# The last three batches of a decoder kernel: matmuls, gelus and one norm in another order, on three more PSUM banks

### What is the reference?

```python
h = shift_token(x)                      # the second 64 columns come from the token before
mu = h.mean(-1, keepdims=True)
var = h.var(-1, keepdims=True)
h = (h - mu) / jnp.sqrt(var + 1e-05) * lg + lb
h = h @ w1 + b1                         # 128 -> 2 x 341
a, g = jnp.split(h, 2, axis=-1)
h = a * jax.nn.gelu(g, approximate=False)
x = x + h @ w2 + b2
...
x = _layernorm(x_before + x)            # out: (8, 256, 128) float32
```

### What was edited?

TensorE's tail does the up matmuls of batch 13 first and the transposes of batch 14 behind the first of them. ScalarE's tail does the gelus of batch 13 under a first load of the Gelu table, then goes back to the Ln and Exp table for two roots, then to Gelu. The norm of batch 14 moves from VectorE to GpSimd's `norm_hidden`. Batch 15's up matmuls get three banks of their own (A, B and D) instead of waiting for the banks of batch 14.

```diff
-    UP, MISC = sh.bank[0:3], sh.bank[3]
-    DOWN = MISC, UP[0]
+    UP, MISC = (sh.bank[0:3], [place[name] for name in "ABD"]), sh.bank[3]
+    DOWN = MISC, UP[0][0]
...
-            if 0 <= b - 5 < TAIL:
+            if 0 <= b - 5 < V - 1:
                 norm_hidden(b - 5)
...
             else:
-                eng.wait_ge(tail_gelu_done, j + 1)
-                eng.wait_ge(tail_gated_done, j + 1)
+                wait_bank(eng, emptied_of=[(("ug1", "up2", "up1")[j], TAIL - 1)])
...
-                    mm = eng.matmul(UP[j][0:HIDS[j], k * T:k * T + T], weights.w1S[L - 1][:, e, a:a + HIDS[j]],
+                    mm = eng.matmul(UP[v - TAIL][j][0:HIDS[j], k * T:k * T + T], weights.w1S[L - 1][:, e, a:a + HIDS[j]],
...
             project_out(15)
-            tail_transposes(14)
             up_gate(13, 0)
             tail_shift()
             up_hidden(13, 0)
+            tail_transposes(14)
             up_gate(13, 1)
+            up_gate(13, 2)
+            up_hidden(13, 1)
+            up_hidden(13, 2)
             tail_up(14, 0)
             tail_up(14, 1)
             tail_up(14, 2)
+            down(13)
             tail_transposes(15)
-            up_gate(13, 2)
-            up_hidden(13, 1)
-            up_hidden(13, 2)
-            down(13)
             tail_up(15, 0)
...
         def tail():                      # ScalarE
+            gelu(13, 0)
+            evac_shift()
             tail_high(14)
-            evac_shift()
+            gelu(13, 1)
+            gelu(13, 2)
+            roots(15)
             last_roots(11)
-            roots(15)
-            gelu(13, 0)
-            gelu(13, 1)
-            tail_high(15)
-            gelu(13, 2)
             tail_gelu(14, 0)
             tail_gelu(14, 1)
             tail_gelu(14, 2)
+            tail_high(15)
             tail_gelu(15, 0)
...
         def tail():                      # VectorE
             last_statistics(11)
             residual(15)
-            tail_norm(14)
+            gated(13, 0)
             statistics(15)
             tail_low(14)
-            last_scale(11)
-            tail_norm(15)
-            gated(13, 0)
-            tail_low(15)
             gated(13, 1)
             gated(13, 2)
+            tail_norm(15)
+            last_scale(11)
+            tail_low(15)
+            tail_gated(14, 0)
             add_output(13)
-            tail_gated(14, 0)
             tail_gated(14, 1)
```

More of the change, by code:

```diff
@@ L1803, in tail_gelu @@
             wait_bank(eng, emptied_of=[(f"up{j}", TAIL - 1)])
-            eng.activation(gate[0:HIDS[j], j, tail_cols(v)], UP[j][0:HIDS[j], 0:T], ACT.Gelu,
+            eng.activation(gate[0:HIDS[j], j, tail_cols(v)], UP[v - TAIL][j][0:HIDS[j], 0:T], ACT.Gelu,
                            bias=weights.b1[L - 1][0:HIDS[j], 3 + j:4 + j]).then_inc(tail_gelu_done, 1)
@@ L2079, in tail_gated @@
             eng.wait_ge(tail_gelu_done, n)
-            eng.scalar_tensor_tensor(out=hid[0:HIDS[j], j, tail_cols(v)], in0=UP[j][0:HIDS[j], T:2 * T],
+            eng.scalar_tensor_tensor(out=hid[0:HIDS[j], j, tail_cols(v)], in0=UP[v - TAIL][j][0:HIDS[j], T:2 * T],
                                      scalar=weights.b1[L - 1][0:HIDS[j], j:j + 1],
```

### What did one profiled run look like?

The page is one execution under the profiler, slowest core; times in us unless marked ns, Lnnn a source line. Parts: engine busy times, 40 slices in busy tenths (PEclk is TensorE's granted clock), DMA queues, the critical chain, the costliest instruction groups (busy, mean ns, idle before and its releaser), DMA issues. The chain is left out here.

```text
span 630.3 us, 18356 instructions
## 1 busy us (share of the span) xinstructions
PE 587.0 (93%) x6890; PEld 450.1 (71%) x6890; DVE 485.1 (77%) x978; ACT 477.4 (76%) x1037; POOL 321.8 (51%) x408
## 2 busy tenths in 40 slices
PE   4899999999999999888899999999999999999875
PEld 3667777776666666555678878888888888887764
DVE  2567777778888888857879888879778797777565
ACT  1277777777888888766788889798797987969542
POOL 4033444444222222118688899676766657766200
PEclk9989999999999999989999999999999999999988
DMA  6400000000000100001031112101111001111001
GB/s 177 128 2 2 2 2 3 3 1 3 1 3 1 53 1 2 3 1 27 24 83 32 32 32 54 32 7 27 32 32 32 18 16 32 31 32 32 22 18 33
DMA packets 21763, 16.74 MB, mean 27 GB/s; under 512 B 8827, under 2 KB 18861, under 8 KB 21677
## 3 DMA queue, kind: packets, MB, share of 16 engines
q1 hardware_dynamic: 21111, 15.31, 9.6%
q10 hardware_dynamic: 566, 0.26, 0.2%
HBM read 7.15 MB, written 1.05 MB: 13 GB/s over the span
## 5 line engine op out<-in xcount | busy, mean ns | idle before, releaser
L688 DVE TENSOR_REDUCE attn_negmax<-banks 128x4 f32<-128x1024 f32 (+1 forms) x128 | 136.8, 1085 | 23.5 <-PE banks L410 19.0
L598 ACT ACTIVATE attn_probs<-banks 128x1024 f32<-128x1024 f32 (+1 forms) x128 | 117.5, 918 | 17.8 <-PE banks L399 14.1
L299 POOL TENSOR_SCALAR_AFFINE_SELECT attn_probs<-attn_probs 128x512 f32<-128x512 f32 x64 | 40.8, 638 | 92.1 <-ACT attn_probs L598 92.1
L1370 PE MATMUL banks<-ffn_wqkvS,ffn_hT 128*128 128x512 f32 x288 | 80.2, 413 | 0.1
L1713 ACT ACTIVATE ffn_probs<-banks,ffn_negmax 128x128 f32<-128x128 f32 x256 | 73.1, 376 | 2.7 <-DVE ffn_negmax L1952 2.4
L288 POOL TENSOR_SCALAR x_all<-attn_y,attn_mv,attn_rstd 128x128 f32<-128x128 f32 x32 | 25.3, 799 | 90.4 <-ACT attn_rstd L616 77.6
L399 PE MATMUL banks<-attn_qm,attn_ks 32*128 32x256 f32 (+1 forms) x512 | 62.8, 322 | 5.0 <-ACT attn_probs L598 2.7
L458 PE MATMUL banks<-attn_probs,va 128*32 128x256 f32 (+1 forms) x1024 | 61.5, 358 | 3.4 <-issue 3.0
L388 PE MATMUL banks<-attn_ks,attn_qs 32*128 32x256 f32 (+1 forms) x512 | 63.4, 326 | 0.1
L399 PEld LDWEIGHTS banks<-attn_qm,attn_ks 32*128 32x128 f32 x512 | 38.8, 185 | 30.1 <-issue 14.0
L1244 POOL TENSOR_TENSOR ffn_q_sum<-ffn_by_cos,ffn_by_sin 128x512 f32<-128x512 f32 x32 | 40.9, 1278 | 35.3 <-DVE ffn_by_sin L1934 34.6
(11 more groups left out here) (209 smaller groups left out, 1555.3 us busy)
## 6 DMA issues: line engine op xcount, KB each, us to landing
ffn_v_back<-ffn_v SPq DMA_DIRECT2D x16, 260.0 KB, 3.3
ffn_v_back<-ffn_v SPq DMA_DIRECT2D x16, 130.0 KB, 3.3
ffn_wqkv<-in_L_ffn_wqkv_dram SPq DMA_DIRECT2D x2, 768.0 KB, 5.2
h<-h SPq DMA_DIRECT2D x15, 63.5 KB
ctx_all<-in_ctx_dram SPq DMA_DIRECT2D x1, 768.0 KB, 8.1
out_dram<-x_all SPq DMA_DIRECT2D x3, 256.0 KB, 2.3
x_all<-in_x_dram SPq DMA_DIRECT2D x1, 512.0 KB, 5.7
ffn_wo<-in_L_ffn_wo_dram SPq DMA_DIRECT2D x2, 256.0 KB
```

What stands on the lines that cost most here:

```text
L299: eng.affine_select(out=diagonal, in_=diagonal, compare_op=ALU.is_ge, fill=0.0, base=0, pattern=[[0, 4], [1, P]], channel_multiplier=-1).t ...
L598: eng.activation(probs[:, u, :, :, q0:T], sh.banks[1][:, :].rearrange("p (b a q) -> p b a q", b=2, a=2)[:, :, :, q0:T], ACT.Exp, scale=SM_ ...
L688: eng.tensor_reduce(negmax[:, m % 2, t, 8 * gp:8 * gp + 8] .rearrange("p (a c b) -> p c b a", c=2, b=2)[:, jp, :, :], sh.banks[2 * (u % 2) ...
L1370: mm = eng.matmul(out, hT[:, v % 2, f, t * P:t * P + P], weights.wqkvS[v // B][:, e, column:column + INNER], start=(i == 0), stop=(i == 2))
```

### What were the times without the change?

| | |
|---|---|
| time, median of 3 runs | 634.04 us (631.36 to 634.25) |
| the profiled execution | 632.1 us, span 630.3 us |
| PE (TensorE) busy | 587.0 us, 93% of the span |
| DVE (VectorE) busy | 485.1 us, 77% |
| ACT (ScalarE) busy | 477.4 us, 76% |
| POOL (GpSimd) busy | 321.8 us, 51% |

### What was predicted before the run?

After the last attention batch, a chain that changes engine often was taken as the bound. Gap 2.45 plus clock 1.6 gave 4.05 us, with a little later wait about 4.2: 634.0 - 4.2 = 629.8 us, range 627.4 to 632.4.

### Did it help?

Run time went down by 0.79%.

The kernel after takes 628.62 us (median of 5 runs, 627.24 to 629.98), against 634.04 us before (5 runs, 631.36 to 634.43). The ratio is 0.9921, with a 95% interval of 0.9899 to 0.9943: about 5 us faster.

The account below looks back on a forecast made before the run.

Parts of the forecast that it names:

- Batch 13's up matmuls fill the gap of 2.45 us in front of batch 14's transposes: TensorE after the last output projection: an up group of batch 13 and the shift matmuls fill the 2.45 us idle.
- GpSimd's norm takes some 3.3 us and is ready when TensorE asks: Batch 14's norm on idle GpSimd: some 3.3 us, ready near 604, about when TensorE asks for it.
- The slow clock goes too, worth up to 1.6 us: TensorE behind the gap: most of the 3.4 us at 0.54 clock should go, worth up to 1.6 us.
- Two more table loads of 1.28 us cost nothing: ScalarE's tail: two added loads of 1.28 us fall under batch 14's up and batch 13's down matmuls, costing nothing.
- The forecast's way to the other side: Clock falls elsewhere and 2.6 us of table loads undo the closed gap: 633.9 us; chance of within 0.5% was 0.32.
- A wait of some 1.2 us stays in front of batch 15's up matmuls: TensorE before batch 15's up matmuls: waits some 1.2 us for ScalarE and VectorE, against 1.22 us before.
- The sum, 2.45 + 1.6 us plus a little: Whole kernel: closed gap plus clock, 4.05 us, plus a little of the later wait, about 4.2 us saved.
- The clock term: TensorE's slow stretch behind the gap: up to 3.4 x 0.46 = 1.6 us gained at full clock.
- Batch 15's up matmuls near 614.5, the last table load near 617.5, the residual add of 14 near 620.5: Tail times forecast by following the chain, instead of 618.83, 621.71 and 624.61 before; nothing changes behind them.

### Why was the prediction right, and where a term was too small?

The prediction was 629.8 us (627.4 to 632.4), faster; measured were 628.62 us against 634.04 us, ratio 0.9921 (0.9899 to 0.9943). The direction and the range held. The reasons held in part, and the sum was too small: 4.2 us were forecast, and the traces show 5.53 us less from the start of the last output projection to the last store (27.30 us before, 21.77 us after).

**The main cause** of the 5.4 us in time is the order of TensorE's own list. Before, TensorE idled 2.45 us in front of the transposes of batch 14, with ready up matmuls of batch 13 behind them in its list. It idled 0.93 us in front of the down matmuls of batch 13, for a gating whose up matmuls stood behind those of batch 14. Both waits are gone. With the other parts of the change kept, putting the transposes of batch 14 back in front of the up matmuls of batch 13 made this tail 2.20 us longer (a gap of 1.96 us on TensorE), and putting batch 14's up matmuls back amid those of batch 13 made it 2.34 us longer (waits of 0.99 and 0.93 us). Batch 15's own banks gave 0.60 us and the norm on GpSimd instead of VectorE 0.43 us, each measured by taking that part away. The four add up to 5.57 us beside the 5.53 us measured, which is chance in part: each was taken from the new order, and none of the four traces has the slow clock of the kernel before in the tail. In the old order the norm's move alone took 1.32 us off the traced tail. In the timed ratios to before, the two runs with TensorE's order put back (0.9967 and 0.9957) have intervals that barely overlap with that of the kernel after (0.9921); those with the old banks (0.9937) and the old norm (0.9947) overlap widely, so these two prices rest on one trace each. The new lists of ScalarE and VectorE were not taken back in any run, so the price of TensorE's order is that beside these lists.

Point by point:

- *Batch 13's up matmuls fill the gap of 2.45 us in front of batch 14's transposes.* Right. TensorE is busy for all 7.16 us from the end of the output projection to the down matmuls of batch 13.
- *GpSimd's norm takes some 3.3 us and is ready when TensorE asks.* Right: it ran from 601.45 to 604.65, 3.20 us, and the transposes started at 604.83 without a wait for it. That it had to be GpSimd was worth little: back on VectorE, the norm cost 0.43 us.
- *The slow clock goes too, worth up to 1.6 us.* Right in direction, too large at the end of the kernel, and tied to the gap too simply. Before, the clock read 0.50, which is the 1.2 GHz level, from 605.5 to 608.9 (the microsecond from 608 on reads 0.54); the fall came one microsecond after the gap of 2.45 us had ended. With that gap filled by nine matmuls whose results nothing uses, in the kernel before, the clock stayed at 1.00 (2.4 GHz), the stretch shrank from 4.70 to 3.30 us, and the tail by 0.98 us; the rest ended in later waits. A gap of 1.96 us in the same place left the clock at 1.00 in two traces. But elsewhere in these kernels an idle stretch of 1.71 us, in the same code, had the clock fall in six traces and not in two, so the length of the gap does not settle it, and how often the kernel before has the slow clock in its tail is open. The Trainium skill ("TensorE: Matmul & The Clock Gate", "What's actually happening") says that the clock follows how busy TensorE has recently been and knows only two levels. On the levels the traces here agree, with 0.50 and 1.00.
- *Two more table loads of 1.28 us cost nothing.* Borne out by the trace after. It has four loads in the tail instead of two; those between the gelus of batches 13 and 14 run at 607.33 and 609.60, under TensorE's up and down matmuls. Batch 14's gelus behind them end at 612.09, and ScalarE then idles 1.01 us for the transposes of batch 15. The forecast's way to the other side, a loss through these loads, did not occur. No run took the loads away alone.
- *A wait of some 1.2 us stays in front of batch 15's up matmuls.* Right in size: 1.02 us, against 1.22 us before. But it is another wait. Before, these matmuls waited for VectorE to free their bank; now they have banks of their own and wait for the low half of batch 15, since its transposes stand behind the down matmuls of batch 13.
- *The sum, 2.45 + 1.6 us plus a little.* This is the step that failed. It added up to 4.2 us where 5.53 us were measured. It left out the wait of 0.93 us in front of the down matmuls of batch 13 (they waited for the last gating; it is gone). That wait belongs to the new order among the up matmuls, which the sum gave no price of its own, though undoing it costs 2.34 us. It also gave the three banks none, where 0.60 us was measured. The clock term was too high by 1.6 - 0.98 = 0.6 us, which hid a part of what was missing. From the end of the projection to batch 15's up matmuls, TensorE's idle time fell by 3.56 us and its busy time by 1.97 us.
- *Batch 15's up matmuls near 614.5, the last table load near 617.5, the residual add of 14 near 620.5.* They came at 614.08, 616.96 and 619.86, in an execution whose projection had started 0.78 us later than before. Set on the same start, each is 1.2 to 1.4 us earlier than forecast: the part the sum had missed.

What stays open: the timed ratios of five of the six experiments lie 0.001 to 0.003 above what their tail lengths alone would give, within their intervals but for the norm back on VectorE, which is just outside; that of the filled gap does not. The kernel before may have the slow clock in some executions and not in others; it was traced once.

### What carries over to other kernels?

Where an engine takes a written-out list strictly in order, look for each wait in its list, and ask what ready work stands behind it and whether the awaited result depends on work that stands too late in the same list. Here one move of each kind on TensorE gave 2.20 and 2.34 us of the tail, while the resources moved with them (an idle engine, three banks) gave 0.43 and 0.60 us in the new order. Such prices hold for the order in which they are taken: the same move of the norm in the old order was 1.32 us of the traced tail. When summing a new order, write down every wait of the old one: the one that was left out was 0.93 us. A stretch at the low clock is not worth its full loss of speed, since part of it hides other waits (1.40 us off the stretch, 0.98 us off the end).

### What did the runs show of the hardware that was not expected?

- **The same short idle stretch lowers the clock in one execution and not in another.** All eight kernels traced here share the code of the attention part. There TensorE idles 1.71 or 1.72 us before the same four matmuls. In six of the eight traces the clock read 0.50 for 3.4 to 6.8 us around or behind this stretch; in two it stayed at 1.00. First the kernel before, then the kernel before with the norm of batch 14 on GpSimd:

```profile
277.69 0.70 PE L399 MATMUL banks<-attn_qm,attn_ks 32*128 32x256 f32 x4 [1.71 <-ACT attn_probs L598]
277.69:284.69 7.00, 7.00 (x45) 4.86 (x45) 2.44 (x4) 3.52 (x5) 0.66 (x2) 0.76 0.01 2
...
278.32 0.50 PE L399 MATMUL banks<-attn_qm,attn_ks 32*128 32x256 f32 x4 [1.71 <-ACT attn_probs L598]
278.32:285.32 7.00, 6.82 (x63) 4.25 (x65) 3.99 (x6) 4.80 (x8) 0.66 (x2) 1.00 0.01 2
```

In the same 7 us the first holds 45 matmuls (mean clock 0.76) and the second 63 (1.00). So the length of one gap does not tell whether the clock falls. In the tail it fell about 1 us after the end of a gap of 2.45 us, and stayed at 1.00 behind gaps of 1.96 us in two kernels and with the 2.45 us filled; from one trace of each kernel that is no rule of length. The two traces without a fall in the attention part are also those whose last output projection starts earliest, at 598.62 and 599.20, against 600.02 to 603.50 in the six others; so traces are best compared from a common instruction.
- **A change of function table cost 1.28 us and no more.** In the kernel after, the gelu before the load at 607.33 ended at 607.32, and the Ln behind it started at 608.63, 0.02 us after the load:

```profile
605.94 1.38 ACT L1774 ACTIVATE ffn_gate<-banks,ffn_b 128x512 f32<-128x512 f32 x2 [0.31 <-PE banks L1492]
...
607.33 1.28 ACT L1670 ACT_TABLE_LOAD   x1
...
608.63 0.29 ACT L1758 ACTIVATE ffn_lnv<-ffn_mv,eps 128x2 f32<-128x2 f32 x1
```

The Trainium skill ("ScalarE: Activation LUTs", "What ACT_TABLE_LOAD costs") puts a switch at about 2.66 us, 1.28 us of load and the rest a drain. The load agrees with the trace; a drain of that size does not show in it, and the measurement decides. By the page's price the two added switches would have been about 2.8 us longer than they were here, which is an estimate worked out from that page.
